# One transformer layer on one core: an instruction order of its own for each engine, and two banks for the turned rows of pairs 1 and 2

**Profiler page.** One profiled execution on the slowest core, in us unless ns is written; L12 is line 12 of the kernel. 1 busy time (PEld: TensorE's weight loads), 2 busy tenths in 40 slices (PEclk: granted clock), 3 DMA queues, 4 the chain that ended last, 5 costly groups with the idle time before them and its releaser, 6 DMA issues.

```text
span 468.7 us, 10386 instructions
## 1 busy us (share of the span) xinstructions
PE 367.9 (78%) x4315; PEld 188.6 (40%) x4315; DVE 222.0 (47%) x780; ACT 285.5 (61%) x329; POOL 68.3 (15%) x115
## 2 busy tenths in 40 slices
PE   6854476486737986898967989889799899999885
PEld 4622122142314543344423544444345444434453
DVE  5764233436282467336553365524744443243254
ACT  1471355437633676658854788768696897898500
POOL 5040111112110122011210112101201111111110
PEclk9855576678875999899987999999899999999979
DMA  7000000000000000000000000000000000000000
GB/s 212 3 2 0 1 1 2 0 2 2 1 1 1 1 13 2 2 1 1 13 3 1 2 14 1 2 1 13 2 2 3 13 1 1 14 2 1 1 12 13
DMA packets 4262, 4.30 MB, mean 9 GB/s; under 512 B 784, under 2 KB 3216, under 8 KB 4208
## 3 DMA queue, kind: packets, MB, share of 16 engines
q1 hardware_dynamic: 4208, 3.55, 2.7%
HBM read 2.50 MB, written 1.05 MB: 8 GB/s over the span
## 4 chain that ended last, share of the span: by engine, by line
PE 49%; DVE 23%; issue 13%; ACT 12%; POOL 2%; DMA 1%; DVEq 0%; POOLq 0%; ACTq 0%
PE mixed L660 19%; PE scores L647 11%; ACT probs L371 10%; PE bench L441 4%; PE bench L500 3%; PE bench L509 3%; PE bench L412 2%; DVE xn L795 2%; PE bench L502 1%; DVE qa L916 1%; DVE st L1062 1%; DVE rs L837 1%; DVE qk L844 1%; DVE quarters L898 1%; POOL rstd L698 1%
## 5 line engine op out<-in xcount | busy, mean ns | idle before, releaser
L371 ACT ACTIVATE probs<-scores 128x1024 f32<-128x1024 f32 (+1 forms) x288 | 262.1, 977 | 117.1 <-PE scores L647 116.7
L660 PE MATMUL mixed<-probs,va 128*18 128x256 f32 (+1 forms) x2304 | 160.4, 401 | 0.0
L647 PE MATMUL scores<-qa,ka 64*128 64x256 bf16 (+1 forms) x1152 | 102.9, 285 | 55.4 <-ACT probs L371 36.0
L647 PEld LDWEIGHTS scores<-qa,ka 64*128 64x128 bf16 x1152 | 40.7, 97 | 116.2 <-ACT probs L371 80.0
L660 PEld LDWEIGHTS mixed<-probs,va 128*18 128x18 f32 x2304 | 56.2, 102 | 64.1 <-issue 37.2
L753 POOL TENSOR_SCALAR_AFFINE_SELECT probs<-probs 128x512 f32<-128x512 f32 x64 | 41.7, 676 | 211.5 <-ACT probs L371 211.5
L713 POOL TENSOR_TENSOR rs<-ve,half 128x2 f32<-128x2 f32 x21 | 15.3, 730 | 127.5 <-DVE ve L1067 127.5
L1123 DVE TENSOR_SCALAR hid<-bench,wib_s 128x256 f32<-128x256 f32 x28 | 12.3, 479 | 35.7 <-PE bench L502 35.7
L441 PE MATMUL bench<-ident_b,parts 128*128 128x128 bf16 x224 | 19.8, 240 | 5.9 <-ACT ka L361 3.3
L916 DVE COPY qa<-bench 128x1024 bf16<-128x1024 bf16 x14 | 9.7, 692 | 30.1 <-PE bench L441 30.1
L1209 DVE COPY oa<-mixed 128x256 f32<-128x256 f32 x16 | 6.8, 422 | 30.7 <-PE mixed L660 30.7
(11 more groups left out here) (169 smaller groups left out, 342.3 us busy)
## 6 DMA issues: line engine op xcount, KB each, us to landing
xs<-x SPq DMA_DIRECT2D x4, 256.0 KB, 5.2
y<-out_s SPq DMA_DIRECT2D x7, 128.0 KB, 1.8
bias_s<-bias SPq DMA_DIRECT2D x1, 340.0 KB, 3.8
wi_s<-wi SPq DMA_DIRECT2D x1, 256.0 KB, 5.0
wff_s<-wo_ff SPq DMA_DIRECT2D x1, 256.0 KB, 4.7
wqkv_s<-wqkv SPq DMA_DIRECT2D x1, 192.0 KB, 2.8
oa<-lora_b SPq DMA_DIRECT2D x3, 64.0 KB, 4.7
y<-out_s SPq DMA_DIRECT2D x2, 64.0 KB, 1.6
```

The lines of the kernel that those rows point to most:

```text
L371: act.activation(probs[n % NB][:, :, 0:used], scores[n % RING][:, :, 0:used], ACT.Exp, scale=SCALE)\
L647: mm = pe.matmul(scores[n % RING][:, bank, col:col + w], ka[lo:lo + HR, pair, kt * P:(kt + 1) * P], qa[lo:lo + HR, pair, q:q + w], start=T ...
L660: mm = pe.matmul(mixed[r.bank][32 * hd:32 * hd + GV, r.q_from[j]:r.q_from[j] + w], va[:, kt, r.g, hd, :], probs[n % NB][:, bank, col:col + w],
```

**Timings so far.**

| | before |
|---|---|
| median of three runs (lowest to highest) | 470.45 us (469.17 to 471.48) |
| the profiled execution's own time | 470.43 us |
| its span | 468.7 us |
| TensorE busy | 367.9 us (78%) |
| ScalarE busy | 285.5 us (61%), 262.1 of it in 288 exponentials |
| VectorE busy | 222.0 us (47%) |
| GpSimd busy | 68.3 us (15%) |
| TensorE busy from 40 to 140 us | 58.5 of 100 us |
| TensorE busy from 400 to 440 us | 37.0 of 40 us |

**Task.**

```python
x = x + layernorm(attention(layernorm(x)))          # q, k = rope(x Wq), rope(x Wk); softmax(q k / sqrt(8)) v; Wo
x = x + layernorm(ffn(layernorm(x)))
# ffn: top1 = argmax(gate); relu(x wi + lora_A[top1] lora_B[top1] + wi_b) wo + wo_b
```

**Change tried.**

`SLOTS` is gone. Each engine walks through a string of its own, one letter for each stage, taken from a list schedule. The letters: N statistics of one load of x, 0, 1 and F the projection, G rotation, parts and bound, T turned rows, S one score tile, X one exponential, V one round's values (on VectorE the copy of a finished bank), M one mask, B the test of the flag, E the rest of the layer, W matmuls that only keep TensorE running, L the expert matrices.

```diff
-HEAD = "01010GGGGGTTGTT"
-EARLY = ["xy10aGbG", "xyaGbV1G", "xyabV", "xyTTTTVGGBab",
-         "xyabVF", "xyaFbV", "xyaFbVF", "xyabVGG", "xyabVGG", "xyaTbVT", "xyaTbVT", "xyVGGBab"]
...
-SLOTS = slots()
+ORDER = {
+    "PE":
+        "01001WW1WWWWTTTTWWWBSSSSVSSVSTSTVTVTBSSFSFSVSSFVSSVSSVSTSTVSTSTSVFSBSSVSVSFSSVSVSSVFSVSESVSSVSTS"
...
+    "DVE":
+        "NN010N01G01GF1NGGGGTGBGGGGVGTVTBFFGGFFGGGVGTTFBVFGGGGGGFEVLTEFETEBEVEEEFEEEVFGGGGGGFETFETVETETBF"
...
+    "ACT":
+        "GGGTTTXXGGXXXGXXTXTXXXXXXGGXXXGXXTXXTXXXXXXXXXXGGXXGXXXXXXTXXXXTXXXXXXXXXXXXXXXXXXXXXXXXXXXXXXGX"
...
+    "POOL":
+        "NNNMMMMMMMMMMMMMMMMMMMMMMEMMEMMMMMMMMEEMMEMMMMEMMEMMEMMEMMEEMMMMEMMEEMMMMEEEMMMMEEEMMEMM",
+}
...
-            return (score_banks[k] if i == 0 else bench[1 if i < SPLIT else 0][:, :]).bitcast(BF16)
+            return (score_banks[k] if i == 0 else bench[1 - k % 2 if i < SPLIT else 0][:, :]).bitcast(BF16)
...
+        def go_through(order, chains):
+            for letter in order:
+                next(chains[letter])
...
         def t_pe(i):
             pe = nc.tensor
             for k in range(NTS):
-                if i == 0:
-                    pass
-                elif k:
+                if 0 < i < SPLIT and k >= 2:
+                    wait_rows(pe, i, k - 2)
+                elif i >= SPLIT and k:
                     wait_rows(pe, i, k - 1)
-                elif 1 < i < SPLIT:
-                    wait_rows(pe, i - 1, 3)
-                else:
+                elif i == 1:
+                    pe.wait_ge(fd[1 - k].sem, fd[1 - k].at(0, "v"))
+                elif i:
+                    if i == 2 and k == 0:
+                        wait_rows(pe, 1, 2)
                     pe.wait_ge(fd[i % 2].sem, fd[i % 2].at(i // 2, "v"))
```

More of the change, by code:

```diff
@@ L94 @@
 BW = BF + D
-NF, NG, NTS, NE = 4, 6, 4, 14
+NTS = 4
 ASSIST = 4
 SPLIT = 3
-HEAD = "01010GGGGGTTGTT"
-EARLY = ["xy10aGbG", "xyaGbV1G", "xyabV", "xyTTTTVGGBab",
-         "xyabVF", "xyaFbV", "xyaFbVF", "xyabVGG", "xyabVGG", "xyaTbVT", "xyaTbVT", "xyVGGBab"]
[L112 to L128, removed]
-SLOTS = slots()
+ORDER = {
+    "PE":
+        "01001WW1WWWWTTTTWWWBSSSSVSSVSTSTVTVTBSSFSFSVSSFVSSVSSVSTSTVSTSTSVFSBSSVSVSFSSVSVSSVFSVSESVSSVSTS"
+        "VSTESVSSTVSETSVSSBSSVSVESSVSESVSFSSVESVSSVSESSVSVSESSVFSESSVSVSESSVSVSVSFSVSTVETVTETBSSFESFSSVSF"
+        "SVSVSSVSSTSVSVSSTESVESSVSTSVSSVTSVSSVSFESVESSVESSVEESSVSESVSFSSEVSBSSVSVSFSVSSVESSVSTSVSVSSTVSSV"
+        "STSVSSTESVESSVSVSSEFVESSVESSVEESSVSESVSFSSEVSSVESSVSVSSVSFSVSSBSSVESVESSVSTSVSTSVSSVSTSVESSVESSV"
+        "ESSVESESSVSVSESVSSVSETSSVSVSESVSSVSVSSVSESVESSVSSVESSVSESSVSVSESSVSVSESBSSESVSVSESVSVSESVSSEVSSV"
+        "SVSSVSSEVESSVSSVESSVESSVESSVESSVSESVSSEVSSVSESVSESVSSVSSVSSVESSVESSVSSVESSVESSVESSVESSVSESSVSVV",
+    "DVE":
+        "NN010N01G01GF1NGGGGTGBGGGGVGTVTBFFGGFFGGGVGTTFBVFGGGGGGFEVLTEFETEBEVEEEFEEEVFGGGGGGFETFETVETETBF"
+        "EFGGGGFETFETEEGTGVTEFEEEEEEFGBGGGVFEFEETGTGTETEEEEFVEEEEEFGEGGEGEFBEEVEGTGTETEEEEEEETVEEEEEEEEEB"
+        "EEVEEEEEEEEEEEEEVEEEEEEEEEEEEEV",
+    "ACT":
+        "GGGTTTXXGGXXXGXXTXTXXXXXXGGXXXGXXTXXTXXXXXXXXXXGGXXGXXXXXXTXXXXTXXXXXXXXXXXXXXXXXXXXXXXXXXXXXXGX"
+        "XXXXXXXXXXXXXXXXXXXXXXXGXXXXXXXXXXXXXXXXXXXXXXXXXXXXXXXXXXXGXXXXXXXXXXXXXXXXXXXXXXXXXXXXXXXXXXXX"
+        "XXXGXXXXXXXXXXXXXXXXXXXXXXXXXXXXXXXXXXXXXXXXXXXXXXXXXXXXXXXXXXXXXXXXXXXXXXXXXXXXXXXXXXXXXXXXXXXX"
+        "XXXXXXXXXXXXXXXXXXXXXXXXX",
+    "POOL":
+        "NNNMMMMMMMMMMMMMMMMMMMMMMEMMEMMMMMMMMEEMMEMMMMEMMEMMEMMEMMEEMMMMEMMEEMMMMEEEMMMMEEEMMEMM",
+}
 def layer(nc, x, wqkv, wo, bias, gate_a, wi, wi_b, lora_b, wo_ff, cos, sin, out):
@@ L296, in load_unsafe @@
             return engine.value_load(unsafe[0:1, p:p + 1], min_val=0, max_val=1)
+        def go_through(order, chains):
+            for letter in order:
+                next(chains[letter])
+            for stages in chains.values():
+                assert next(stages, "end") == "end"
         def chain(stage_of, first, n):
@@ L329, in g_act @@
             act = nc.scalar
-            yield
             act.wait_ge(gd.sem, gd.at(i, "qk"))
@@ L346, in g_act @@
                     act.copy(*copy_of(i, name)).then_inc(copies_act.sem, 1)
-            yield
-            if i < ASSIST:
+                yield
                 act.wait_ge(gd.sem, gd.at(i, "part2"))
@@ L361, in t_act, with exponentials @@
                     act.copy(turned_to(i, k), turned_at(i, k).rearrange("p (a t) -> p a t", t=P)).then_inc(out_act, 1)
-                yield
+                    yield
         @block.scalar
         def _(act):
[L366 to L383, removed]
+            def exponentials():
+                for n in range(2 * NR):
+                    used = 2 * ROUNDS[n // 2].width(n % 2)
+                    act.wait_ge(scores_ready, n + 1)
+                    if n >= NB:
+                        act.wait_ge(probs_used, (n - NB) // 2 + 1)
+                    act.activation(probs[n % NB][:, :, 0:used], scores[n % RING][:, :, 0:used], ACT.Exp, scale=SCALE)\
+                       .then_inc(probs_ready, 1)
+                    yield
+            go_through(ORDER["ACT"], {"X": exponentials(), "G": chain(g_act, 0, NP), "T": chain(t_act, 0, NP)})
             act.wait_ge(tp.sem, tp.at(0, "hTa"))
@@ L395, in f_pe @@
             m, xn, xnT = bench[1 if i == 1 else 0], xn_[:, i % 2, :, :], xnT_[:, i % 2, :]
[L398 to L401, removed]
+            if i == 2:
+                pe.wait_ge(fd[0].sem, fd[0].at(0, "v"))
+            if i > 1:
                 wait_rows(pe, i - 1, 3)
@@ L452, in e_pe @@
                 pe.wait_ge(w2_in, 8 * 16)
-                wait_rows(pe, SPLIT - 1, 3)
+                wait_rows(pe, SPLIT - 1, 2)
             else:
@@ L522, in warm_head @@
         def warm_head():
[L524 to L527, removed]
+            for name in "rc rs qk prod rest part2 kmax c0 red".split():
+                nc.tensor.wait_ge(gd.sem, gd.at(0, name))
+                warm(4, mixed[0])
                 yield
-            yield
-            yield
         def tail_pe():
@@ L638, in begin_piece @@
                     pe.sem_inc(rm_pe, RMP0[p + 1] - RMP0[p])
[L640 to L663, removed]
+            def all_scores():
+                for n in range(2 * NR):
+                    r, j = ROUNDS[n // 2], n % 2
+                    w, kt, q = r.width(j), r.kts[j], r.q0 * P + r.q_from[j]
+                    if n >= RING:
+                        pe.wait_ge(probs_ready, n - RING + 1)
+                    for bank, col, hd in r.places(j):
+                        lo, pair = HR * (hd % 2), (GH * r.g + hd) // 2
+                        mm = pe.matmul(scores[n % RING][:, bank, col:col + w],
+                                       ka[lo:lo + HR, pair, kt * P:(kt + 1) * P],
+                                       qa[lo:lo + HR, pair, q:q + w], start=True, stop=True)
+                    mm.then_inc(scores_ready, 1)
+                    yield
@@ new lines, in all_values @@
+            def all_values():
+                for r in ROUNDS:
+                    pe.wait_ge(probs_ready, 2 * r.n + 2)
+                    if r.last:
+                        pe.wait_ge(masked, MASKED[r.n])
+                    if r.begins and r.p:
+                        pe.wait_ge(mixed_out, 2 * (r.p - 1) + r.bank + 1)
+                    for j in range(2):
+                        n, w, kt = 2 * r.n + j, r.width(j), r.kts[j]
+                        for hd, (bank, col, _) in sorted((pl[2], pl) for pl in r.places(j)):
+                            mm = pe.matmul(mixed[r.bank][32 * hd:32 * hd + GV, r.q_from[j]:r.q_from[j] + w],
+                                           va[:, kt, r.g, hd, :], probs[n % NB][:, bank, col:col + w],
+                                           start=(r.begins and j == 0), stop=(r.ends and j == 1), skip_group_check=True)
+                    mm.then_inc(probs_used, 1)
+                    yield
@@ L665, in _, with tests @@
+            def tests():
+                for p in range(NP):
+                    begin_piece(p)
+                    yield
             pe.wait_ge(consts, 7)
-            lanes = {"0": f_pe(0), "1": f_pe(1), "F": chain(f_pe, 2, NP), "T": chain(t_pe, 0, NP),
-                     "E": chain(e_pe, 0, NP - 1)}
             pe.wait_ge(set_late, 1)
@@ L671, in _, with norm_pool @@
             warm(20, mixed[0])
[L672 to L691, removed]
+            go_through(ORDER["PE"], {"0": f_pe(0), "1": f_pe(1), "F": chain(f_pe, 2, NP), "T": chain(t_pe, 0, NP),
+                                     "E": chain(e_pe, 0, NP - 1), "S": all_scores(), "V": all_values(), "B": tests(),
+                                     "W": warm_head()})
             tail_pe()
-        def norm_pool(pool, c):
-            s = slice(LOAD * c, LOAD * (c + 1))
+        def norm_pool(c):
+            pool, s = nc.gpsimd, slice(LOAD * c, LOAD * (c + 1))
             pool.wait_ge(ln1, 3 * c + 3)
```

(70 more changed lines are left out.)

**Estimate beforehand.** The prediction took TensorE to bound the kernel in steady state, with ScalarE close behind. From 470.5 us it took 24 for early pieces and 5 for later slices and added 3 for the head: 444 us, range 427 to 461.

**Effect.** The edit saved 17.0% of the run time.

| | before | after |
|---|---|---|
| median of the runs beside each other | 469.87 us (4 runs) | 390.57 us (4 runs, 387.83 to 391.75) |
| ratio | | 0.830, 95% interval 0.825 to 0.835 |
| span of the profiled execution | 468.7 us | 386.0 us |
| TensorE busy, and not busy | 367.9 and 100.8 us | 344.9 and 41.1 us |
| mean granted clock, of full speed | 0.876 | 0.975 |

A forecast was written before the change was run, and what follows sets the result against it.

The forecast's parts named there:

- the place of the bound: VectorE takes pair 1's bound only behind the copies of its turned rows, leaving 5.5 us with nothing to run; smaller for later pairs.
- 24 us for the early pieces: Gain from filling TensorE's idle time between 35 and 152 us, counted as two thirds of 35 us.
- 5 us for the later slices: Gain from filling gaps in later slices, where TensorE mostly stands at 8 or 9 tenths already: perhaps 5 us.
- The 8 tenths: TensorE's assumed busy share from 35 to 152 us after the change: 82 us instead of 117, 35 us less.
- the cut by a third: Only two thirds of 35 us counted, since each early pair's chain stays serial on VectorE with little attention to cover it.
- The 5.6 tenths: TensorE's busy share before the change, read from ten slices from 35 to 152 us, 56 tenths in all.
- 3 us lost in the head: VectorE takes the second norm load before the first normalisation, so xn starts near 10 us rather than 6.22: about 3 us lost.
- The last 28 us: The end of the kernel, forecast to be untouched by the change.
- The way to a slower time: In-order engines stall on fixed orders where durations differ from the schedule's, about 1 us at some ten places: 478 us; slower 0.10.

The follow-up runs named there:

- the old orders: The changed kernel with the engine orders of the kernel before written out as strings, leaving only the two banks for turned rows of pairs 1 and 2: 467.45 us.

**Why the prediction was wrong.**

444 us was forecast, 427 to 461 as the range, and 390.57 us measured. The sign was right, and so was the reading that the kernel waited for order and not for work. The cause named for it, the place of the bound, is a part and not the larger one, and the two gains in the sum were far too small: 24 us for the early pieces measured 55.8 us, and 5 us for the later ones 32 us.

**The main cause.** The gain comes from VectorE, ScalarE and GpSimd going through their stages in orders of their own. With TensorE's order left exactly as in the changed kernel, but the other three made to take their stages in TensorE's order, the kernel took 463.8 us, nearly the 470.4 us of before. VectorE and GpSimd following alone cost 51 us (441.8 us), ScalarE alone 21 us (411.5 us). With all three following, TensorE's waits for VectorE's stages of F and T came to 32.3 us, with the orders of the change to 4.8 us. At one place in that trace VectorE stands still for 6.86 us before a result of E (it reads it as `fb`), while a projection of the next pair is ready; it reads that (`qkb`) 9 us late, and TensorE then waits 5.65 us for the last stage of the same projection. The Trainium skill, Perfetto Trace Analysis, in the section on the Tensor Engine Instruction, says that ScalarE, VectorE and GpSimd are strict first-in first-out. This trace agrees: `qkb` was taken 9 us after its input was ready, behind `fb`. The single lists tried here were made by a rule from TensorE's order, not by a scheduler that knew it had only one list, so what the best single list would take is open; the one of before took 470 us. No run had TensorE's old order beside the new ones of the others, so what TensorE's new order is worth as a whole is open too; one part of it, values multiplied between the two scores of a round, cost 13 us when it was put back (403.6 us).

**The bound behind the copies, counted for the early pieces: right, but one part of several.** The prediction read from 5.5 us with nothing to run, between the start of pair 1's bound and the next score, that the bound's place held the early pieces back. The row gives 4.76 us of idle time; TensorE was still multiplying values when the bound began. Put back behind the copies in the new orders, the bound cost 31 us (421.9 us); put ahead of them in the old orders, it won 12.6 us (454.9 against 467.5 us). It is real, and worth more in the new orders than in the old, but it is not the larger part.

**24 us for the early pieces: this term failed most.** The estimate took TensorE's busy time as fixed, let the stretch run at 8 tenths, which gave 35 us, and cut that by a third for the serial chain of each pair (two thirds of 35 are 23). The 8 tenths were right: in pieces 0 to 2 TensorE is now busy 54.56 of 68.5 us. But the busy time itself was 71.66 us before, for 734 matmuls against 720 now; the granted clock was 0.68 and is 0.90. At 8 tenths with the old busy time the stretch would be 71.66 / 0.8 = 89.6 us, so 21 us more came with the smaller busy time, of which the 14 matmuls fewer are about 2 us (an estimate by the mean of one, 71.66 / 734 us) and the rest goes with the clock. And the cut by a third was wrong: the stretch reached its 8 tenths in spite of the serial chain. Measured, these pieces win 55.8 us. The 5.6 tenths themselves were read from digits that are cut off and not rounded: from 35 to 152 us TensorE was busy 70.6 of 117 us, 6.0 tenths, so the same working would have given 29 us and not 35.

**5 us for the later slices: failed.** Slices at 8 and 9 were taken as full. From the end of piece 2 to that of piece 7 the kernel won 32 us. TensorE's idle time fell from 14.5 to 3.9 us in pieces 3 and 4 and from 21.3 to 5.8 us in pieces 5 to 7, 26 us in all; the other 6 us are busy time, at a better clock (0.92 to 0.98, 0.97 to 1.00). Putting the values back behind the second score costs 7 us in pieces 5 to 7, putting the bound back 6 us, and VectorE with GpSimd following TensorE 24 us, more than the 20.5 us won there. Slices at 8 and 9 held 35.8 us of idle time in 300 us, more than was won.

**3 us lost in the head: the mechanism was right, the size half.** VectorE did wait for the second load, 3.11 us, and xn started at 9.59 instead of 6.22 us. The flag of pair 0 came 6.0 us later (27.61 instead of 21.61 us); the statistics of the third and fourth load and stages of pair 1 now stand among pair 0's on VectorE, and no run took them out to price them. It was won back: piece 0 ended 9.3 us earlier all the same. The last 28 us were forecast to stay as they are; the tail went from 22.8 to 22.0 us.

**The two banks.** The prediction gave them no term of their own. With the turned rows of pairs 1 and 2 in one bank again the kernel took 394.7 us, 4 us more.

**The way to a slower time did not come.** The prediction priced stalls of the fixed orders at about 1 us in ten places and gave 478 us for it; 470.5 and 10 are 480.5. Such stalls did not outweigh the gain: TensorE's waits before scores that no semaphore explains, where it reads a flag, fell from 17.4 to 5.8 us, and its waits before turned rows from 5.9 to 0.7 us.

**What to carry to other kernels.**

When several engines walk one shared list of stages, ask of each engine which of its stages wait for another engine, and what it could do meanwhile that stands behind them: the same work on the bottleneck in the same order took 391 us with the other engines' orders free and 464 us with them tied to it by a rule. Size such a gain from the bottleneck's busy time at the clock that it has when kept at work, not from the busy time measured while it starved, and add up the idle time of the stretches that look full; tenths read from a row of slices are too coarse for either.

**What the runs showed of the hardware.**

Where TensorE starved, its own instructions took longer as well, so the gaps cost more than their length. The sixteen value matmuls of a round at the diagonal, in the timeline of before, first at 42 us, in a stretch of 20 us (40 to 60 us) with a granted clock of 0.50 (1.2 GHz throughout) in which TensorE was busy 8.9 us, and then at 426 us, in a stretch (400 to 440 us) with 1.00 (2.4 GHz):

```profile
41.93 1.48 PE L660 MATMUL mixed<-probs,va 128*18 128x256 f32 x16
...
425.62 0.84 PE L660 MATMUL mixed<-probs,va 128*18 128x256 f32 x16
```

That is a factor of 1.76. Over the kernel the mean granted clock rose with TensorE's share of busy time: 0.879 at 79% with the old orders (467 us), 0.904 at 80% on one list (464 us), 0.939 at 84% with the bound put back (422 us), 0.975 at 89% after, with 366.1, 368.3, 355.4 and 344.9 us of busy time for the same 4,309 matmuls. It is not a strict order: one bank has 0.951 at 89%, values behind both scores 0.969 at 86%. The Trainium skill, TensorE: Matmul & The Clock Gate, Part 1, puts it so: "the default state is throttled, and activity releases the throttle". The traces agree: between the kernel with the old orders and the changed one, which have the same matmuls, the mean clock rose from 0.879 to 0.975 as TensorE was kept at work.
